# The prologue of a cross-attention and feed-forward kernel in another order, and the steps of all engines written out

**Trace summary.** How to read it: one execution, slowest core, us unless ns; L and a number is a source line. 1 busy time by engine, 2 the same in 40 slices (tenths; PEclk the granted TensorE clock), 3 DMA queues, 4 the chain that set the end, 5 groups by cost and what they waited for, 6 DMA issues and landing times.

```text
span 683.5 us, 12610 instructions
## 1 busy us (share of the span) xinstructions
PE 589.9 (86%) x4459; PEld 315.2 (46%) x4488; DVE 505.1 (74%) x1083; ACT 399.9 (59%) x617; POOL 428.9 (63%) x346
## 2 busy tenths in 40 slices
PE   5474849999999989899999989999999999999494
PEld 2132335554546454555545454545455554545251
DVE  4742787787878768787878778878888786858464
ACT  3555526566585837475766748474756566372631
POOL 8753343958667674939486765849393957364563
PEclk9777979999999999999999999999999999999898
DMA  8578836566867575786946684767857684435004
GB/s 297 179 164 172 232 107 136 124 211 146 229 129 237 108 218 123 164 205 138 254 109 212 142 237 93 210 144 184 193 134 223 145 191 103 151 83 165 16 16 153
DMA packets 170732, 110.66 MB, mean 162 GB/s; under 512 B 135856, under 2 KB 161968, under 8 KB 164656
## 3 DMA queue, kind: packets, MB, share of 16 engines
q1 hardware_dynamic: 170672, 109.88, 63.0%
HBM read 39.07 MB, written 16.78 MB: 82 GB/s over the span
## 4 chain that ended last, share of the span: by engine, by line
POOL 23%; DVE 22%; PE 21%; issue 19%; ACT 9%; SPq 4%; POOLq 0%; DMA 0%; DVEq 0%; ACTq 0%
PE ps_proj L362 14%; POOL pT_lo L1115 7%; POOL res L1126 4%; DVE res L883 4%; POOL yq L1111 3%; DVE res L847 3%; ACT pT_hi L654 3%; POOL xn_hilo L1104 3%; DVE nmax L841 2%; PE ps_score L394 2%; POOL res L1122 2%; DVE attT_lo L899 2%; POOL rstd L1095 2%; PE ps_tr L447 2%; DVE q_max L863 2%
## 5 line engine op out<-in xcount | busy, mean ns | idle before, releaser
L362 PE MATMUL ps_proj<-xnT,wq_hi 128*128 128x512 f16 x512 | 156.4, 388 | 11.6 <-DMA xnT<-xn_hilo 11.6
L1115 POOL TENSOR_TENSOR pT_lo<-p,pT_hi 128x1024 f16<-128x1024 f32 x48 | 101.5, 2129 | 38.7 <-ACT pT_hi L654 38.6
L616 ACT ACTIVATE attT_hi<-ps_tr 128x512 f16<-128x512 f32 x64 | 38.0, 597 | 145.5 <-PE ps_tr L447 145.5
L1104 POOL TENSOR_TENSOR xn_hilo<-xn,xn_hilo 128x512 f16<-128x512 f32 x64 | 74.5, 1174 | 54.0 <-ACT xn_hilo L616 54.0
L362 PE MATMUL ps_proj<-wo_hi,attT_hi 128*128 128x512 f16 x256 | 97.2, 380 | 4.8 <-DVE attT_lo L899 4.7
L362 PE MATMUL ps_proj<-xnT,wq_lo 128*128 128x512 f16 x256 | 99.0, 387 | 0.0
L1100 POOL TENSOR_TENSOR rstd<-ve,half 128x2 f32<-128x2 f32 x32 | 22.4, 701 | 121.3 <-DVE ve L858 121.3
L362 PE MATMUL ps_proj<-wo_hi,attT_lo 128*128 128x512 f16 x256 | 97.0, 379 | 0.0
L362 PE MATMUL ps_proj<-wo_lo,attT_hi 128*128 128x512 f16 x256 | 97.0, 379 | 0.0
L841 DVE TENSOR_REDUCE nmax<-ps_score 128x16 bf16<-128x1024 f32 x64 | 77.7, 1216 | 13.8 <-PE ps_score L394 13.8
L1126 POOL TENSOR_TENSOR res<-res,bias_b 128x512 f32<-128x512 f32 x64 | 79.4, 1273 | 11.1 <-DVE pT_lo L824 11.1
(11 more groups left out here) (94 smaller groups left out, 1247.9 us busy)
## 6 DMA issues: line engine op xcount, KB each, us to landing
x_in<-in_x SPq DMA_DIRECT2D x16, 1024.0 KB, 6.9
res<-in_x SPq DMA_DIRECT2D x16, 1024.0 KB, 5.7
out_x<-res SPq DMA_DIRECT2D x15, 1024.0 KB, 4.8
q_hilo<-qT_hi SPq DMA_DIRECT2D x64, 128.0 KB, 2.4
q_hilo<-qT_lo SPq DMA_DIRECT2D x64, 128.0 KB, 2.4
q_max<-qT_hi SPq DMA_DIRECT2D x64, 128.0 KB, 2.4
y<-in_L_xattn_Wq SPq DMA_DIRECT2D x1, 1024.0 KB, 11.2
pT_hi<-in_L_ffn_ternary_weight SPq DMA_DIRECT2D x1, 1024.0 KB, 16.8
```

What stands on the lines that cost most here:

```text
L362: last = pe.matmul(dst, lhsT, rhs, start=k0 and n == 0, stop=k1 and n == len(pairs) - 1)
L1104: gp.tensor_tensor(xn_hilo[:, t, 1, :], xn[:, t % 2, :], xn_hilo[:, t, 0, :], ALU.subtract).then_inc(xn_split, 1)
L1115: gp.tensor_tensor(pT_lo[:, 2 * c:2 * c + 2, :].rearrange("p a n -> p (a n)"), p32[:, c % 2, :], pT_hi[:, 2 * c:2 * c + 2, :].rearrange("p ...
```

**Timings so far.**

- time, median of 3 runs (lowest, highest): 686.86 us (686.12, 686.9)
- profiled execution, its time: 685.64 us
- its span: 683.5 us
- granted clock of TensorE, mean: 0.964 of full speed
- TensorE (matmuls) busy: 589.9 us, 86%
- VectorE busy: 505.1 us, 74%
- GpSimd busy: 428.9 us, 63%
- ScalarE busy: 399.9 us, 59%
- TensorE busy in the first 100 us: 55.5 us
- TensorE busy, 115 to 155 us: 38.08 of 40 us

**Task.**

```python
def _L0_xattn_ref(q, k, v, Wq, bq, Wk, bk, Wv, bv, Wo, bo):
    qh = (q @ Wq + bq).reshape(B, LQ, HEADS, D_K).transpose(0, 2, 1, 3)
    kh = (k @ Wk + bk).reshape(B, LKV, HEADS, D_K).transpose(0, 2, 1, 3)
    vh = (v @ Wv + bv).reshape(B, LKV, HEADS, D_K).transpose(0, 2, 1, 3)
    scores = jnp.einsum('bhqd,bhkd->bhqk', qh, kh) * scale
    attn = jax.nn.softmax(scores, axis=-1)
    out = jnp.einsum('bhqk,bhkd->bhqd', attn, vh)
    concat = out.transpose(0, 2, 1, 3).reshape(B, LQ, D_MODEL)
    return concat @ Wo + bo

def _L0_ffn_ref(x, ternary_weight, bias, act_scale):
    scale = jnp.maximum(act_scale, 1e-05)
    x_int = jnp.clip(jnp.round(x / scale), -QB, QB)
    x_dq = jnp.nan_to_num(x_int * scale, nan=0.0, posinf=10000.0, neginf=-10000.0)
    w = ternary_weight.astype(jnp.float32) - 1.0
    return jnp.einsum('bsi,oi->bso', x_dq, w) + bias

x = x + jnp.tanh(g_xattn[0]) * _L0_xattn_ref(_layernorm(x, axis=-1), ctx_512, ctx_512, Wq, bq, Wk, bk, Wv, bv, Wo, bo)
x = x + jnp.tanh(g_ffn[0]) * _L0_ffn_ref(_layernorm(x, axis=-1), ternary_weight, bias, act_scale)
return x
```

**Patch.** x of group 0 is loaded first, in two halves, and its layer norm comes first on all engines. K and V are split from PSUM to their high (ScalarE) and low (VectorE) halves with no float32 buffer between; they keep the factor 16 of the weights, which the scale of the softmax and of the output takes in. V is projected after the first queries. The bias of V is not added to V: it is multiplied by Wo once and added to the output bias. The moves of the first keys and queries go out in parts with semaphores of their own, queries ahead of the second transposition of xn. GpSimd writes its zeros as float32 words and takes the high half of Wk. ScalarE, VectorE and GpSimd run all steps written out, without a loop. The diff, cut (in the parts of ScalarE and VectorE the removed lines are left out; they stand in the kernel above):

```diff
 PSCALE_LN = 6 * 0.6931471805599453
-SM_SCALE = float(DK) ** -0.5 / WSCALE
...
@@ -214,32 +217,33 @@
         block = ctx.enter_context(nc.Block())
-        def run_steps(engine, step):
-            with engine.Fori(0, (LOOP_END - LOOP_START) // 4) as it:
-                for n in range(4):
-                    step(LOOP_START + n + 4 * it, (LOOP_START + n) // 2 + 2 * it, (LOOP_START + n) % 2,
-                         (LOOP_START + n) // 2 % 2)
-            for s in range(LOOP_END, LAST_STEP + 1):
+        def kv_bank(n):
+            return ps_score[:, 1 - n % C // 2, n % 2 * 512:(n % 2 + 1) * 512]
+        def run_steps(step):
+            for s in range(1, LAST_STEP + 1):
                 step(s, s // 2, s % 2, s // 2 % 2)
         @block.sync
         def _(sp):
+            sp.sem_inc(x_loaded[0], 16)
+            for n in range(2):
+                sp.dma_start(x_in[:, 0, 2 * n:2 * n + 2, :], x_g[0][:, 2 * n:2 * n + 2, :]).then_inc(x0_loaded[n], 16)
             sp.dma_start(ctx32, ctx_in.rearrange("b k n -> (b k) n")
                          .rearrange("(r p) n -> p r n", p=P)).then_inc(ctx_loaded, 16)
             sp.dma_start(wk32, wk.rearrange("(k p) n -> p k n", p=P)).then_inc(wk_loaded, 16)
-            sp.dma_start(bk_c[:, :], bk).then_inc(bk_loaded, 16)
-            sp.dma_start(x_in[:, 0, :, :], x_g[0]).then_inc(x_loaded[0], 16)
-            sp.dma_start(wv32, wv.rearrange("(k p) n -> p k n", p=P)).then_inc(wv_loaded, 16)
-            sp.dma_start(bv_b[:, :], bv.rearrange("(a b) -> a b", a=1).partition_broadcast(P)).then_inc(bv_loaded, 16)
+            sp.dma_start(bqk_c[:, 0, :], bq).then_inc(bqk_loaded, 16)
+            sp.dma_start(bqk_c[:, 1, :], bk).then_inc(bqk_loaded, 16)
             sp.dma_start(wq32, wq.rearrange("(k p) n -> p k n", p=P)).then_inc(wq_loaded, 16)
             sp.dma_start(x_in[:, 1, :, :], x_g[1]).then_inc(x_loaded[1], 16)
-            for dst, src in ((bq_c[:, :], bq),
+            sp.dma_start(wv32, wv.rearrange("(k p) n -> p k n", p=P)).then_inc(wv_loaded, 16)
+            for dst, src in ((bv_c[:, :], bv),
                              (sc_in[:, 0:1], g_x.rearrange("(a b) -> a b", a=1).partition_broadcast(P)),
                              (sc_in[:, 1:2], g_f.rearrange("(a b) -> a b", a=1).partition_broadcast(P)),
...
             transpose_xn(0, 0)
             sp.wait_ge(xn_ready, T)
             sp.dma_start(x_in[:, 0, :, :], x_g[2]).then_inc(x_loaded[0], 16)
+            sp.wait_ge(zeroed, 6)
+            sp.wait_ge(masks_ready, 4)
             sp.wait_ge(kv_split, C)
-            place_keys(0, 0)
+            for part in key_parts(0)[0:2]:
+                move_keys(*part, 0, kb_first[0])
+            for n in range(2):
+                sp.wait_ge(qT_ready, 2 * n + 2)
+                for part in QUERY_PARTS[0:2]:
+                    move_queries(*part, n, q_first[0])
+                if n == 0:
+                    transpose_xn(1, 1)
+                    sp.wait_ge(xn_ready, 2 * T)
+                    sp.dma_start(x_in[:, 1, :, :], x_g[3]).then_inc(x_loaded[1], 16)
+            move_keys(*key_parts(0)[2], 0, kb_first[1])
+            for n in range(2):
+                move_queries(*QUERY_PARTS[2], n, q_first[1])
             sp.wait_ge(kv_split, C + B // 2)
             for half_n in range(2):
                 for row, src in ((0, v2_hi), (KEYS, v2_lo)):
                     sp.dma_start(v_all[row:row + KEYS, half_n:B:2, :],
                                  src[half_n * KEYS:(half_n + 1) * KEYS, :, :]).then_inc(v_moved, 16)
-            transpose_xn(1, 1)
-            place_queries(-1, 0)
-            place_queries(-1, 1)
+            sp.wait_ge(kb_first[0], K_HI_MOVES)
+            sp.wait_ge(kb_first[1], K_MOVES - K_HI_MOVES)
+            sp.sem_inc(kb_ready, K_MOVES)
+            sp.wait_ge(q_first[0], Q_HILO_MOVES)
+            sp.wait_ge(q_first[1], Q_MOVES - Q_HILO_MOVES)
+            sp.sem_inc(q_placed, Q_MOVES)
             sp.wait_ge(v_moved, 64)
             place_values(0, 0)
-            for s in range(LAST_STEP + 1):
-                step(s, s // 2, s % 2, s // 2 % 2)
+            step(0, 0, 0, 0)
+            run_steps(step)
...
             pe.wait_ge(wk_ready, 1)
             def project_kv(n):
-                if n >= 2:
-                    pe.wait_ge(kv32_ready, n - 1)
+                if n >= C:
+                    pe.wait_ge(kv_split, n - C + 1)
                 if n == C:
                     pe.wait_ge(wv_ready, 1)
                 cs = slice(n % C * P, (n % C + 1) * P)
@@ -526,54 +555,65 @@
                               (wk_lo[:, k, cs], ctxT_hi[:, k, :])) if n < C else
                              ((ctxT_hi[:, k, cs], wv_hi[:, k, :]), (ctxT_hi[:, k, cs], wv_lo[:, k, :]),
                               (ctxT_lo[:, k, cs], wv_hi[:, k, :])))
-                    last = split_mm(ps_score[:, 1, (n % 2) * 512:(n % 2 + 1) * 512], pairs, k == 0, k == CI - 1)
+                    last = split_mm(kv_bank(n), pairs, k == 0, k == CI - 1)
                 last.then_inc(kv_projected, 1)
-            for n in range(C + B // 2):
+            def transpose_wt(n):
+                bank = ps_tr[:, n, :].bitcast(BF16)
+                for k in (n, n + 2):
+                    for o in range(C):
+                        last = pe.transpose(bank[:, (k // 2) * D + o * P:(k // 2) * D + (o + 1) * P],
+                                            wtb[:, o, k * P:(k + 1) * P], identb[:, :])
+                last.then_inc(wt_transposed, 1)
+            def project_bv():
+                pe.wait_ge(bv_ready, 1)
+                pe.wait_ge(wo_ready, C)
+                for k in range(C):
+                    last = split_mm(ps_tr[:, 1, :], ((bv_hi[:, k, :], wo_hi[:, k, :]), (bv_hi[:, k, :], wo_lo[:, k, :]),
+                                                     (bv_lo[:, k, :], wo_hi[:, k, :])), k == 0, k == C - 1)
+                last.then_inc(bv_projected, 1)
+            for n in range(C):
                 project_kv(n)
-            def transpose_wt(k):
-                if k == 0:
-                    pe.wait_ge(wtb_ready, 1)
-                if k >= 2:
-                    pe.wait_ge(wt_ready, k - 1)
-                bank = ps_score[:, 0, (k % 2) * 512:(k % 2) * 512 + 256].bitcast(BF16)
-                for o in range(C):
-                    last = pe.transpose(bank[:, o * P:(o + 1) * P], wtb[:, o, k * P:(k + 1) * P], identb[:, :])
-                last.then_inc(wt_transposed, 1)
-            pe.wait_ge(wq_ready, C)
-            for c in range(C):
+            for k in range(C):
+                pe.wait_ge(wq_ready, k + 1)
+                project_q(0, -1, 0, 0, range(k, k + 1))
+            for c in range(1, C):
                 project_q(0, -1, 0, c)
-                if c > 0:
-                    transpose_wt(c - 1)
-            transpose_wt(C - 1)
-            pe.wait_ge(wt_ready, C)
-            pe.wait_ge(kv32_ready, C + B // 2)
-            pe.wait_ge(zeroed, 6)
+            for n in range(B // 2):
+                project_kv(C + n)
+            pe.wait_ge(wtb_ready, 1)
+            transpose_wt(0)
+            transpose_wt(1)
             project_q(1, 0, 1, 0)
+            pe.wait_ge(kv_split, C + B // 2)
+            pe.wait_ge(kb_first[0], K_HI_MOVES)
+            pe.wait_ge(q_first[0], Q_HILO_MOVES)
             score_for_max(0, 0, 0, 0)
             score_for_max(0, 0, 0, 1)
-            project_q(1, 0, 1, 1, range(0, C // 2))
             score_for_max(0, 0, 0, 2)
             score_for_max(0, 0, 0, 3)
+            pe.wait_ge(wt_ready, 2)
+            project_bv()
+            project_q(1, 0, 1, 1, range(0, C // 2))
+            transpose_max(0)
             project_q(1, 0, 1, 1, range(C // 2, C))
-            transpose_max(0)
-            project_q(1, 0, 1, 2, range(0, C // 2))
+            pe.wait_ge(q_first[1], Q_MOVES - Q_HILO_MOVES)
+            pe.wait_ge(kb_first[1], K_MOVES - K_HI_MOVES)
             score(0, 0, 0)
-            project_q(1, 0, 1, 2, range(C // 2, C))
             score(0, 0, 1)
-            for n in range(2):
-                project_q(1, 0, 1, 3, range(2 * n, 2 * n + 2))
-                score(0, 0, 2 + n)
+            project_q(1, 0, 1, 2)
+            score(0, 0, 2)
+            score(0, 0, 3)
+            project_q(1, 0, 1, 3)
+            pe.wait_ge(biases_ready, 1)
             for t in range(T):
                 apply_v(0, 0, 0, t)
                 if t >= 2:
                     transpose_att(0, t - 2)
-            pe.wait_ge(wo_ready, C)
-            for s in range(LOOP_START, LAST_STEP + 1):
-                step(s, s // 2, s % 2, s // 2 % 2)
+            run_steps(step)
...
+                act.wait_ge(kv_projected, n + 1)
+                if n < C:
+                    nc.scalar.activation(kT_hi[:, n, :], kv_bank(n), ACT.Identity,
+                                         bias=bqk16[:, 1, n:n + 1]).then_inc(kv_hi_ready, 1)
+                else:
```

(181 more changed lines are left out.)

132 lines of the change are left out of this document (21 added, 111 removed).

**Effect.** Change in run time: -3.0%.

The changed kernel took 665.8 us (median of 4 runs, 665.06 to 666.51) against 686.49 us before (685.84 to 686.9): a ratio of 0.970, with an interval of 0.968 to 0.972, or 20.7 us less.

What follows compares the result with a forecast made beforehand. The prediction took the kernel to be bound by TensorE from step 1 on, over 90 per cent busy. Less 23 us for the prologue and 5 for the loop, 686.9 us became 659, 80 per cent between 650 and 669.

Steps and rivals of the forecast that it cites:

- an earlier start of the first full step carries through: From step 1 on, every microsecond by which that step starts earlier should reach the end; the prologue gives 23 us.
- Two of its terms: Prologue: first query projection 14 us earlier, at about 24 us; projection to scores down from 27 to about 22.5 us.
- The first query projection: Prologue: x loaded first, low halves end near 19 us, transposes 4.5 us later; projection at about 24 us, not 38.49.
- From projection to scores: Prologue: 27 us shrink to about 22.5, as q_max and low key moves are not waited for; scores at 46 to 47.
- Between the scores and V: Prologue: TensorE's 11.9 us wait for VectorE shrinks; after bv's projection, its bias and unhidden probabilities, 4 us are kept.
- The loop: Loops of ScalarE, VectorE and GpSimd: two jumps at 2.2 us are 4.4; with entry and exit, 5 us gained.
- the allowance for the rest of the loop: Something for the loop's entry and exit, which takes the 4.4 us of two jumps to 5 us.
- unrolled code that stalls while it is fetched: ScalarE, VectorE and GpSimd stall 2.5 us in each of 14 steps, costing 35 us: about 694 us; slower, chance 0.03.

**Why the prediction was right, and where it missed.**

The kernel was forecast at 659 us, between 650 and 669, and took 665.8. The direction and the way in which the gain reaches the end were right: an earlier start of the first full step carries through, because TensorE is busy for 95 per cent of the time there (38.08 of 40 us before), and the loop has a cost of its own. The sum of the forecast was 28 us, and 20.7 came. Two of its terms were too high by about 8 and 6 us and the others too low by about 5 in all. That these errors partly cancelled is luck: the two terms that were too high would alone have put the time at some 672 us, outside the range.

**Main cause of the outcome.** About two thirds of the gain are the prologue's and one third is the loop's. The kernel before with only its loops written out took 679.14 us (0.990 of before); the changed kernel with the loops put back took 672.22 us. So the loops cost about 7 us and the new prologue brings about 13.5. In the traces step 1 starts at 88.24 us in place of 100.93. 6.4 of these 12.7 us come before the first query projection, with x loaded first; 1.3 are lost again up to the first scores; 6.5 come between the first scores and the first product with V, where TensorE waited 11.9 us for VectorE and now waits 2.1; the last 1.1 come behind it, where TensorE now runs at a granted clock of 1.00 in place of 0.72. With only the splitting of Wo put ahead of the first scores in the kernel before, the wait fell to 6.9 us and the kernel to 681.41 us.

**The first query projection: 14 us earlier was forecast, 6.4 measured.** This step failed. The forecast had the low halves of xn ready at 19 us and took the 4.5 us from the last of them to the transposed one from the old trace. There the last large load, of Wo, had landed at 29.1 us, and the second transposition was issued at 34.1. With x first, the transposition reaches the queue at 18.5 us, while the weights are still under way, and it stayed there 9.07 us until Wo had landed at 27.7 us. With the ternary weights and Wo loaded behind the transposition, it took 2 us, the projection started at 25.8 us in place of 32.1, and the kernel took 660.29 us. That is 5.3 of the 7 us that the forecast was too low. The 1.8 us that the projection is then still behind the forecast 24 lie on the engines: the statistics started at 5.25 us and not near 4, and GpSimd took the high half of Wk and two masks (10.0 to 16.2 us) before the first low half of xn, so that the last one was ready at 21.4 us. The Trainium skill says, in "DMA: Bandwidth & Descriptors", section "Queues, rings and completion order", that each DMA engine takes the descriptors of one queue in ring order; the trace agrees with it, as a transposition behind 1 MB loads took 11.0 us to land and 4.3 us without them.

**From projection to scores: 27 us were to shrink to 22.5, and became 28.4.** This step failed too. Leaving the maxima's queries and the low keys out of the wait was to bring 4.5 us. But the second half of the queries stood behind the second transposition and a 1 MB load of x. With this load moved behind the queries the stretch was 26.1 us; what the other 3.6 us are was not isolated. The first product with V came 4.3 us earlier, 2.9 us of it because TensorE, no longer idle for 5 us directly ahead of the scores, ran the next stretch at a granted clock of 1.00 and not 0.81. That did not help the kernel: TensorE then waited 6.5 us for the queries of step 1, the clock fell over this wait, and the kernel took 669.97 us. With the load behind the moves of V the wait was 4.7 us, and the time 667.9 us. The single queue of moves is a second path into step 1. In the changed kernel its last move would land at some 89.7 us (an estimate), and TensorE arrives at 91.0, so the queue's path is nearly as long as that of the engines.

**Between the scores and V: 4 us forecast, 6.5 measured** (29.4 to 22.9 us). The mechanism was right, and the size was off: the wait fell by 9.9 us and 3.4 of them were lost again, where 7.9 had been set aside for the projection of bv and for the probabilities that nothing hides any longer.

**The loop: 5 us forecast, about 7 measured.** Two jumps of 2.2 to 2.5 us were read correctly from the steps of 39.1 and 36.9 us. What was too small is the allowance for the rest of the loop; a turn of four steps with the loop in the changed kernel took 149.3 us, against 146.4 without. The forecast named one way to be slower, unrolled code that stalls while it is fetched. It did not show: VectorE's first instruction of a step waited 0.3 us in all for its issue, and all steps took 36.6 us.

**What to carry to other kernels.**

When work is moved to the front of a kernel, the loads that used to be finished by then are not: take the latency of a transfer on the new path from a stretch with the same traffic ahead of it, and issue large loads that are needed late behind the transfers that are needed soon. Before shortening a path on the engines, follow the queue of transfers to the same point, as it is issued in order and a large load moved out of one path's way falls into the next one's. Count a wait of TensorE with the clock that it costs behind it, and not by its length alone. A hardware loop over a long body should be priced at its jumps, by the step that goes over one, and tried written out.

**What the runs showed of the hardware.**

- Going round the loop left VectorE without work for 4.3 us though nothing it waited for was missing, and made that step 2.5 us longer. The Trainium skill puts an unconditional branch at about 51 ns ("Advanced Engine Details and Errata", section "Control Flow Timing"). The measured stop is some eighty times this, so by that figure the branch itself is not what costs; what does was not isolated here.
- A DMA transposition behind loads in flight is not only slow to land but holds the queue of its engine: 9.07 us on it, against 1.8 to 2.1 us with the two weight loads behind it, and later moves wait too. In the kernel before, the first transposition, issued at 26.5 us while Wo landed at 29.1, stayed on the queue for 3.2 us, and the second, at 34.1, for 1.9.
- Zeros written by GpSimd as float32 words took about half the time of the same bytes as float16: 1.80 us for 128x2048 float16 before, 0.96 us for 128x1024 float32 after, and 3.51 against 1.80 us for the larger tile. The Trainium skill states for memsets of VectorE that one takes a cycle per element whatever the type ("VectorE: DVE Perf Modes", section "Zero memsets can be issued as uint32 (trn2)"); the times on GpSimd follow the same rule, as 128x2048 elements took 1.80 us as float16 and as float32.
- A wait of TensorE costs more than its length. From the first scores of step 1 to its row maxima the same work took 8.7 us at a granted clock of 1.00, 10.0 us at 0.86 behind 6.5 us without work, and 10.3 us at 0.83 behind 4.7 us without work.
